# Fill of cross attention: unread products on TensorE, key chunks every fourth tick, queries split by GpSimd and ScalarE

**Profile.** One profiled execution on the slowest core, in us unless ns is written; L12 is line 12 of the kernel. 1 busy time (PEld: TensorE's weight loads), 2 busy tenths in 40 slices (PEclk: granted clock), 3 DMA queues, 4 the chain that ended last, 5 costly groups with the idle time before them and its releaser, 6 DMA issues. The chain is left out here.

```text
span 1749.2 us, 33421 instructions
## 1 busy us (share of the span) xinstructions
PE 1648.5 (94%) x13206; PEld 533.2 (30%) x13206; DVE 1486.4 (85%) x1791; ACT 1218.6 (70%) x2136; POOL 277.8 (16%) x250
## 2 busy tenths in 40 slices
PE   6989999999999999999999997999979999998698
PEld 3342222222222222222222223334533333332343
DVE  6789999999999999999999956696577887875645
ACT  3318999999999999999999997664254333343422
POOL 2310000000000000000000020701625444455000
PEclk9658999999999999999999998999989999999799
DMA  4204111020020110200230002111100000000010
GB/s 104 26 6 51 14 16 16 2 30 2 2 30 2 19 13 1 31 2 1 31 86 2 2 1 86 36 37 50 49 1 1 1 1 1 1 22 0 7 36 25
DMA packets 23718, 36.79 MB, mean 21 GB/s; under 512 B 6509, under 2 KB 18383, under 8 KB 22784
## 3 DMA queue, kind: packets, MB, share of 16 engines
q1 hardware_dynamic: 23560, 34.65, 10.4%
HBM read 22.55 MB, written 0.52 MB: 13 GB/s over the span
## 5 line engine op out<-in xcount | busy, mean ns | idle before, releaser
L1275 DVE TENSOR_REDUCE at_mx_sb<-ps 128x2 f32<-128x992 f32 (+1 forms) x832 | 922.0, 1180 | 18.1 <-PE ps L1071 15.7
L1260 ACT ACTIVATE ca_prob_sb<-ps 128x512 f32<-128x512 f32 x1632 | 883.4, 599 | 33.5 <-PE ps L1113 21.6
L1128 PE MATMUL ps<-ca_prob_sb,ca_vs_sb 128*32 128x256 f32 (+1 forms) x6320 | 526.8, 399 | 11.1 <-ACT ca_ao_sb L1212 7.3
L1071 PE MATMUL ps<-ca_ks_sb,ca_qs_sb 48*128 48x496 bf16 (+1 forms) x1664 | 322.7, 385 | 4.8 <-DVE at_mx_sb L1275 3.7
L1113 PE MATMUL ps<-ca_qs_sb,ca_ks_sb 50*128 50x512 bf16 x1632 | 315.7, 388 | 0.0
L1128 PEld LDWEIGHTS ps<-ca_prob_sb,ca_vs_sb 128*32 128x32 f32 x6320 | 127.2, 108 | 338.4 <-ACT ca_prob_sb L1260 177.0
L2678 ACT ACTIVATE vl_prob_sb<-ps 128x1024 f32<-128x1024 f32 x104 | 104.7, 1007 | 176.3 <-PE ps L2563 170.3
L1113 PEld LDWEIGHTS ps<-ca_qs_sb,ca_ks_sb 50*128 50x128 bf16 x1632 | 76.8, 93 | 327.4 <-ACT ca_prob_sb L1260 314.1
L2795 POOL TENSOR_TENSOR vl_total_sb<-vl_total_sb,vl_prob_sb 128x512 f32<-128x512 f32 x96 | 135.2, 1408 | 131.3 <-ACT vl_prob_sb L2678 128.1
L2690 DVE TENSOR_REDUCE vl_mx_sb<-ps 128x2 f32<-128x1024 f32 (+1 forms) x112 | 125.6, 1140 | 24.4 <-PE ps L2541 23.7
L1349 POOL CAST at_hl_sb<-at_top_sb 128x8 bf16<-128x8 f32 x16 | 3.0, 189 | 892.3 <-DVE at_top_sb L1282 892.3
(11 more groups left out here) (510 smaller groups left out, 1395.9 us busy)
## 6 DMA issues: line engine op xcount, KB each, us to landing
ca_ks_sb<-im_work_sb SPq DMA_DIRECT2D x14, 306.0 KB
mi_weights_sb<-m_w SPq DMA_DIRECT2D x16, 256.0 KB, 3.1
ca_ks_sb<-im_work_sb SPq DMA_DIRECT2D x14, 204.0 KB
im_work_sb<-ctx_T SPq DMA_DIRECT2D x1, 2401.5 KB, 13.4
mi_even_sb<-c_even SPq DMA_DIRECT2D x1, 2048.0 KB, 9.5
mi_anchors_sb<-c_odd SPq DMA_DIRECT2D x1, 2048.0 KB, 7.8
mi_anchors_sb<-c_odd_back SPq DMA_DIRECT2D x1, 2048.0 KB, 8.0
ca_ao_sb<-ctx_rows SPq DMA_DIRECT2D x3, 576.0 KB, 11.6
```

Of the source, the lines that this page charges most:

```text
L1071: ins = nc.tensor.matmul(A[s % 2][:, h, 0:width], x.qs[64 * h:64 * h + SPLIT_ROWS, g, hf * HALF + qt * P:hf * HALF + (qt + 1) * P], x.ks[g ...
L1128: ins = nc.tensor.matmul(PV[32 * k:32 * k + 32, cols], vs[:, v:v + 32], x.prob[:, (n0 + 2 * (t % 2) + h) % PROBS, cols], start=t < 2 and p ...
L1260: nc.scalar.activation(x.prob[:, n % PROBS, :], score_bank(u, e), ACT.Exp, scale=scale).then_inc(probs, 1)
L1275: nc.vector.tensor_reduce(mx[:, u % 2].rearrange("p (h t) c -> p h t c", h=2)[:, :, qt, c:c + 1], A[s % 2][:, :, 0:width], AX.X, ALU.max). ...
```

**Old kernel.**

| | before |
|---|---|
| median of 3 runs | 1755.08 us |
| profiled execution's own time | 1750.99 us |
| its span | 1749.2 us |
| TensorE busy | 1648.5 us (94%) |
| VectorE busy | 1486.4 us (85%) |
| ScalarE busy | 1218.6 us (70%) |
| GpSimd busy | 277.8 us (16%) |
| mean granted clock of TensorE | 0.956 |

**Task.**

```python
def _L0_xattn_ref(x, y, wq, bq, wk, bk, wv, bv, wo, bo):     # 16 heads of 8
    q = x @ wq.T + bq
    k = y @ wk.T + bk
    v = y @ wv.T + bv
    ...
    score = jnp.einsum('bhqd,bhkd->bhqk', q, k) * scale
    attn = jax.nn.softmax(score, axis=-1)
    out = jnp.einsum('bhqk,bhkd->bhqd', attn, v)
    ...
    return out @ wo.T + bo

x = _layernorm(x + _L0_attn_ref(...))
x = _layernorm(x + _L0_xattn_ref(x, ctx_768, ...))     # the change is in here
x = _layernorm(x + _L0_ffn_ref(...))
# second layer: the same three kinds of step
```

**Patch.** Four things. TensorE does one or two products behind each value tile whose result nobody reads (the identity, bf16, against 512 columns, into a free bank). The last six chunks of keys are projected behind ticks 1, 5, 9, ... 21 instead of 1, 6, 11, ... 26. The three operations that split a half of the queries go from VectorE (ahead of ticks 6 and 10) to GpSimd (the differences, behind its last chunk of keys) and ScalarE (the middle part, ahead of value rows 6 and 7). SyncE issues the last stacks of keys ahead of those of the queries.

```diff
--- before.py
+++ after.py
@@ -989,6 +989,7 @@
          "values", "max_ps", "max_done", "hl_ready", "rows_in", "sums_out", "atr", "fold_ps", "folded", "divided", "top_ready"))
     acp = [m.sem(f"at_acp{i}") for i in range(2)]
     flip_ps = m.sem("at_flip_ps")
+    q_rested, q_middle = m.sem("at_q_rested"), m.sem("at_q_middle")
     mt_ready, keys_in, q0_ps, q0_full, q_split, q_second = (m.sem("at_" + n) for n in ("mt_ready", "keys_in", "q0_ps", "q0_full", "q_split", "q_second"))
     q_stacked = [m.sem(f"at_q_stacked{g}") for g in range(NPAIR)]
     image = ImageStart(m, ctx)
@@ -1024,11 +1025,11 @@
                 sp.dma_start(x.qs[r:r + 2, g, hf * HALF:(hf + 1) * HALF], mt[8 * h:8 * h + 8, :]).then_inc(rows_in, 16)
 
         keys.stack_first_pair(sp, 1)
+        for j in range(2, len(KEY_CUTS) - 1):
+            keys.stack_first_pair(sp, j)
         sp.wait_ge(q_low, 2)
         for h in range(2):
             x.stack_queries(sp, 0, h, HALF, NT, q_second)
-        for j in range(2, len(KEY_CUTS) - 1):
-            keys.stack_first_pair(sp, j)
         deliver(0)
         sp.wait_ge(x.gather_done, 2)
         x.load_ones(sp, 1, m.a["c_ones2"])
@@ -1150,6 +1151,11 @@
                 if 4 <= j < 4 + NU - 1:
                     fold(j - 4)
 
+        def unread(count):
+
+            for _ in range(count):
+                nc.tensor.matmul(S[2], m.identb[:], x.first[:, 0, :], start=True, stop=True)
+
         def value_tile(t):
             i = t // 4
             if t == 0:
@@ -1178,8 +1184,9 @@
             next_tick()
             if n < KT:
                 value_tile(n)
-            if n % 5 == 1 and EARLY_KEYS + n // 5 < NC:
-                keys.project(pe, EARLY_KEYS + n // 5)
+                unread(2 - n % 2)
+            if n % 4 == 1 and EARLY_KEYS + n // 4 < NC:
+                keys.project(pe, EARLY_KEYS + n // 4)
         for n in range(AHEAD):
             next_tick()
         pe.wait_ge(v_sb, n_v)
@@ -1238,10 +1245,17 @@
                                  m.ps[:, i % 2, lo * P:n * P].rearrange("p (t h d) -> p t h d", h=NH, d=HD),
                                  ACT.Identity, **kw).then_inc(v_sb, 1)
 
+        def query_middle(hf):
+            c = slice(hf * HALF, (hf + 1) * HALF)
+            act.wait_ge(q_rested, hf + 1)
+            nc.scalar.activation(x.qp[:, 1, c], q_rest[:, hf, :], ACT.Identity).then_inc(q_middle, 1)
+
         for i in range(n_v):
             if EARLY_KEYS + i < NC:
                 keys.top(act, EARLY_KEYS + i)
                 keys.middle(act, EARLY_KEYS + i)
+            if 6 <= i < 8:
+                query_middle(i - 6)
             value_rows(i)
         def flip(u):
             act.wait_ge(flip_ps, u + 1)
@@ -1295,14 +1309,6 @@
                                     s4[:, :, :, 0:HD], r.rearrange("p (c h) -> p c h", h=2).unsqueeze(3).to_broadcast([P, 4, 2, HD]),
                                     ALU.mult).then_inc(divided, 1)
 
-        def split_queries(hf):
-            c = slice(hf * HALF, (hf + 1) * HALF)
-            dve.wait_ge(q_full, hf + 1)
-            dve.wait_ge(q_top, hf + 1)
-            m.dve(dve, nc.vector.tensor_tensor(q_rest[:, hf, :], q32[:, hf, :], x.qp[:, 0, c], ALU.subtract))
-            m.dve(dve, nc.vector.tensor_copy(x.qp[:, 1, c], q_rest[:, hf, :]))
-            nc.vector.tensor_tensor(x.qp[:, 2, c], q_rest[:, hf, :], x.qp[:, 1, c], ALU.subtract).then_inc(q_low, 1)
-
         dve.wait_ge(x.w_in, 128)
         dve.wait_ge(q0_full, 2)
         m.dve(dve, nc.vector.scalar_tensor_tensor(q0_rest, x.first[:, 0, :], x.cols0[:, 1:2], q0, ALU.mult, ALU.add))
@@ -1310,8 +1316,6 @@
         nc.vector.scalar_tensor_tensor(x.qs[:, 0, 0:HALF], x.first[:, 1, :], x.cols0[:, 2:3], q0_rest, ALU.mult, ALU.add).then_inc(q_split, 1)
         for u in range(NU):
             for n in range(TICKS):
-                if u == 0 and n in (6, 10):
-                    split_queries((n - 6) // 4)
                 max_tick(u, n)
             maxima(u)
         image.sizes(dve)
@@ -1338,6 +1342,14 @@
         for i in range(EARLY_KEYS, NC):
             keys.rest(pool, i)
             keys.low(pool, i)
+        halves = [slice(hf * HALF, (hf + 1) * HALF) for hf in range(2)]
+        for hf, c in enumerate(halves):
+            pool.wait_ge(q_full, hf + 1)
+            pool.wait_ge(q_top, hf + 1)
+            nc.gpsimd.tensor_tensor(q_rest[:, hf, :], q32[:, hf, :], x.qp[:, 0, c], ALU.subtract).then_inc(q_rested, 1)
+        for hf, c in enumerate(halves):
+            pool.wait_ge(q_middle, hf + 1)
+            nc.gpsimd.tensor_tensor(x.qp[:, 2, c], q_rest[:, hf, :], x.qp[:, 1, c], ALU.subtract).then_inc(q_low, 1)
         for h in range(2):
             pool.wait_ge(ln.xt_ready[h], 1)
         nc.gpsimd.tensor_tensor(m.xtok[:], m.xtok[:], x.bo[:].unsqueeze(1).to_broadcast([P, TT, P]), ALU.add)
```

**After the run.** New time over old: 0.9923, so faster.

The changed kernel took 1742.26 us (median of five runs, 1736.61 to 1745.39) against 1754.86 us of the kernel before (five runs, 1749.84 to 1759.27). The ratio is 0.9923, with a 95% interval of 0.9895 to 0.9951, a gain of about 13 us. The profiled execution took 1745.39 us, its span is 1743.6 us, and the mean granted clock rose from 0.956 to 0.974. The profiled execution of the kernel before took 1750.99 us, less than its median, so the two profiles lie only 5.6 us apart.

The account below looks back on a forecast made before the run. TensorE was taken to bound the fill's first 24 ticks: 31 us, plus 33 us for the other 28, gives 64 instead of 72, a gain of 8 us. Forecast 1746 us, range 1737 to 1765.

Parts of the forecast that it names:

- its condition: Fill of cross attention: the gain of 8 us holds if the denser work holds TensorE's full clock.
- the 77 unread products: Fill, TensorE: 1.5 a tick at 0.22 to 0.31 us each at full clock, making a tick 1.05 to 1.2 us.
- moves of work into slack: Fill: query splits leave VectorE for engines with slack; the queries' later copies are not needed until unit 1.
- The price of 0.9 us: Fill, TensorE: each of six key projections adds about 0.9 us, now one in four ticks.
- VectorE's waits: Fill before the change: VectorE's query splits and waits for TensorE together took 10.5 of 72.1 us.
- The first 24 ticks: Start of the fill: key projections make these ticks TensorE's, about 1.3 us each, 31 us.
- The 28 behind them: Rest of the fill: the 28 ticks after the first 24 take 33 us.
- The forecast 64 us: Whole fill after the change: 64 us instead of 72.
- the forecast 8 us of fill: Gain in the fill, from 72 to 64 us, if the denser work holds the full clock.
- The warm start of the first scores: First scores: a warm start may give 1 to 2 us more.
- The way to the other side: Fill: clock falls all the same, 77 products cost at least 0.43 us each, 33 us, about 1788 us; slower 0.18.

**Why the direction was right and the size too small.**

**The main cause.** TensorE now runs nearly all of the fill, the 52 ticks in which VectorE takes the first maxima, at 2.4 GHz; before, it ran all but its first 8 us at 1.2. The granted clock from 60 to 110 us is 1.00 where it was 0.50, and the time from the first score pair to the reduction of the maxima fell from 75.5 to 61.4 us. Of these 14.1 us, 4.5 are the query splits that VectorE no longer does; in the other 9.6 VectorE no longer waits for scores, which TensorE makes sooner at full clock (without products a tick takes 0.73 us there and 1.25 us at half clock). No run changed the clock and nothing else. The fill is long enough to cover the measured gain (ratio 0.9923, 0.9895 to 0.9951, about 13 us). The two profiled executions themselves differ by only 5.6 us, as the one after began its fill 5.2 us later and lost 3.4 us behind the last maxima; over the eight kernels the times stand nearly in the order of the fills. The prediction named the clock and its condition, that the denser work holds it at full, and forecast 9 us.

**What holds the clock was only half seen.** The prediction gave the credit to the 77 unread products and took the other parts for moves of work into slack. The products alone made the kernel slower (1764.18 us, fill 85.8 us): the clock held for 40 us and fell behind a wait of 1.78 us. Undoing one part of the changed kernel at a time cost 3.9 us of fill for the products, 8.3 us for the query split and 21.8 us for the keys' place. These add up to far more than 14.1, and in each of the three runs the clock was at half for part of the fill. So the condition held, but not for the reason given: 10.2 of the 14.1 us came without the products, and the time without them, 1744.4 us, is not clearly apart from 1742.26. The fourth part, SyncE's order of the stacks, was undone by itself in no run; its share is open.

**The keys' place was the step missed.** The prediction priced it as six projections of 0.9 us pressed into fewer ticks, a cost. In the changed kernel it takes away a wait: with the last chunk behind tick 26, ScalarE sat in that chunk's chain with GpSimd while value tile 28 needed ScalarE's copy. That wait was to be read before: TensorE waited 1.26 us at that tile at 97.43 us, though there the clock had been at half for 38 us already. That its removal kept the clock up was not foreseen, and to that extent the right direction was luck. With every fifth tick restored, and that single copy moved ahead of the chain instead, the fill was 63.0 us against 83.2 and the clock stayed full to the last tick. So for this fall it is the wait, not the density of projections; the 83.2 us are of a single run.

The price of 0.9 us fits by chance. It is the mean duration of one matmul (0.890 us) over both clocks, and a projection is two: from start to start 0.96 us at full clock (59.03 to 59.99 us after) and 1.85 us at half (68.34 to 70.19 us before).

**The split of the queries had no price of its own.** It was lumped with VectorE's waits, and taken only as VectorE's time, of which it is 4.5 us. Put back, it lengthened the fill by 8.3 us: TensorE waited 1.53 and 2.00 us for VectorE, and behind the second wait the clock was at half for 10 us.

**The terms of the sum.** The fill was taken to start at 55.2 us; its first pair starts at 51.84 us, so 3.4 us of it were left out. A reduction was priced at its mean duration of 1.184 us, but reductions overlap: four in a row take 4.48 us, (4.48 - 1.184) / 3 = 1.10 us from start to start. Fifty-two are then 57.2 us and not 61.6. The first 24 ticks were sized well, 30.4 us (57.01 to 87.38 us) against 31 forecast. The 28 behind them, with their last reduction, took 31.1 us against 33. The forecast 64 us were 61.4. The two errors point the same way, 3.4 us at the start and 2.6 at the end, and turn the forecast 8 us of fill into 14.1. A product at full clock cost 0.22 us, the low end of the forecast: (1.17 - 0.73) / 2, from a tick with two and a tick without.

**The warm start of the first scores did not come.** One to two us had been hoped for. The six ticks behind the fill have no unread products, the clock is 0.50 from 120 to 130 us, and from the first maxima to the last unit's the two kernels take the same 871.9 us.

**The way to the other side is real, and its price per product was right.** It was that the clock falls all the same and each product then costs 0.43 us. The kernel with the keys behind every fifth tick shows it: behind the fall two ticks take 3.79 us (97.80 to 101.59), 1.90 each against 1.25 at half clock before, so (1.90 - 1.25) / 1.5 = 0.43 us for a product. That kernel took 1767.4 us and the one with the products alone 1764.18, not the 1788 of that case, since the clock fell only 38 to 42 us into the fill. Unread products pay only where nothing stops TensorE: at full clock they fit in a tick, at half clock they are the bound and did not bring the clock back in 44 us.

The Trainium skill, page "TensorE: Matmul & The Clock Gate", section "A second HAM failure mode: psum-queue depth-cycling", tells of a kernel whose brief idle times between groups of matmuls made the clock go back and forth. In this case, single waits of 1.78 and 2.00 us amid otherwise dense work were followed by half clock, which agrees; back and forth within the fill it went in one kernel only, the one with the splits put back on VectorE.

**What to carry to other kernels.**

Where a stretch runs at half clock, look in the timeline for what stops TensorE just ahead of the fall, and take that wait away before relying on filler: with the unread products in place, one copy of ScalarE in the wrong place was worth 20.2 us of fill. There need not be a wait to find: in the kernel before, the clock fell behind waits of 0.35 us and less. Filler products may widen the margin (3.9 us of fill here, not clear of noise in time), but at half clock they turn into the bound (10.3 us lost alone). Price back-to-back reductions by their start-to-start time, and take the start of a stretch from its first instruction, not from the first line that looks regular.

**What the runs showed of the hardware.**

- In the kernel before, the clock fell at about 59.5 us, 8 us into the fill, with no wait longer than 0.35 us since the fill began. In the other kernels it fell behind waits of 1.78 us (twice), 2.00 us and 2.79 us. With the unread products in place it did not fall behind waits of 0.94 to 1.54 us in the products-alone kernel, nor behind 1.53 us with the splits put back, nor behind 1.17 us with ScalarE's copy moved. Without the products it fell in the changed kernel at 76 to 78 us, 1 to 3 us behind a wait of only 0.89 us for stacked keys. What exactly decides was not settled.
- With the keys behind every fifth tick, TensorE was busy for 43.76 of 44 us by the profile and stayed at half clock (96 to 140 us, 0.50). With the splits put back on VectorE it returned to full clock after 10 us, while key projections were still among the ticks. Busy time in the profile does not tell whether the clock will rise.
- The first score pair started at 51.2 to 51.8 us in the four kernels that split the queries on VectorE and at 56.4 to 57.9 us in the four that do not. In the changed profile eight small transposes at 20 us took 1.89 us against 1.05 us before, which reads as a later first rise of the clock, though the granted clock stands at 1.00 for 20 to 30 us in both. The profiled run after carries some 5 us of that. Whether this is chance or belongs to the change was not tried, and stays open.
